# Patch stage reordered over three engines, and its last product moved into attention's first step

**Profile.** The page is one execution under the profiler, slowest core; times in us unless marked ns, Lnnn a source line. Parts: engine busy times, 40 slices in busy tenths (PEclk is TensorE's granted clock), DMA queues, the critical chain, the costliest instruction groups (busy, mean ns, idle before and its releaser), DMA issues.

```text
span 378.7 us, 9671 instructions
## 1 busy us (share of the span) xinstructions
PE 349.7 (92%) x3332; PEld 302.3 (80%) x3332; DVE 282.2 (75%) x570; ACT 192.0 (51%) x471; POOL 103.6 (27%) x176
## 2 busy tenths in 40 slices
PE   4989998898999999999994799999999999999991
PEld 3567666787788787878872599899999999999991
DVE  1857688998888888888899627438787887878860
ACT  1571355544555555555554145246565665656640
POOL 5542522122222222222000400423333425224221
PEclk9989999999999999999998699999999999999998
DMA  7471079900000000000002695955655647563100
GB/s 186 147 234 50 23 236 350 333 31 27 26 26 25 25 25 25 25 25 25 25 27 73 235 326 209 366 193 156 231 210 197 248 166 257 181 212 121 37 2 0
DMA packets 24346, 50.30 MB, mean 133 GB/s; under 512 B 2130, under 2 KB 14587, under 8 KB 24195
## 3 DMA queue, kind: packets, MB, share of 16 engines
q1 hardware_dynamic: 20699, 41.56, 32.8%
q0 software_dynamic: 2816, 7.64, 6.1%
q10 hardware_dynamic: 808, 0.79, 0.7%
HBM read 43.78 MB, written 6.62 MB: 133 GB/s over the span
## 4 chain that ended last, share of the span: by engine, by line
PE 77%; DVE 12%; DMA 5%; issue 2%; ACT 1%; SPq 0%; POOL 0%; DVEq 0%; POOLq 0%; ACTq 0%
PE bank L1060 20%; PE bank L1072 13%; PE bank L879 5%; PE bank L818 5%; PE bank L951 5%; PE bank L971 4%; PE bank L891 4%; PE bank L1085 4%; PE bank L1022 4%; DVE w_ring L1441 3%; PE bank L1029 3%; DVE smax L1434 3%; DMA rows_room<-token_rows,from_row 3%; PE bank L885 3%; PE bank L987 2%
## 5 line engine op out<-in xcount | busy, mean ns | idle before, releaser
L1060 PE MATMUL bank<-blkT,w_ring 128*128 128x128 f32 x704 | 83.6, 277 | 0.0
L1060 PEld LDWEIGHTS bank<-blkT,w_ring 128*128 128x128 f32 x704 | 82.0, 194 | 0.2
L766 ACT ACTIVATE rows_room<-bank,b1T 128x128 f32<-128x128 f32 x176 | 49.8, 366 | 27.8 <-PE bank L1060 27.8
L721 ACT ACTIVATE w_ring<-w_ring 114x456 f32<-114x456 f32 x64 | 36.3, 582 | 32.8 <-DVE w_ring L1441 32.7
L756 ACT ACTIVATE w_up<-experts 128x1024 fp32r x34 | 34.1, 1050 | 35.3 <-PE bank L1072 32.2
L561 POOL DMA_INDIRECT rows_room<-token_rows,from_row x22 | 22.6, 1027 | 78.7 <-DVE blk_out L1586 72.6
L1434 DVE TENSOR_REDUCE smax<-bank 114x4 f32<-114x456 f32 x64 | 38.6, 624 | 4.8 <-PE bank L971 4.5
L503 POOL TENSOR_TENSOR rs<-mv,eps 114x1 f32<-114x1 f32 (+2 forms) x23 | 4.4, 191 | 130.5 <-DVE mv L1526 98.7
L1573 DVE TENSOR_TENSOR w_low<-experts,w_up 128x1024 fp32r<-128x1024 f32 x34 | 40.0, 1218 | 0.1
L1072 PE MATMUL bank<-w_up,act_up 128*128 128x256 f32 x136 | 39.8, 293 | 0.0
L1441 DVE TENSOR_TENSOR w_ring<-bank,smax 114x456 f32<-114x456 f32 x64 | 38.5, 621 | 0.0
(11 more groups left out here) (177 smaller groups left out, 643.6 us busy)
## 6 DMA issues: line engine op xcount, KB each, us to landing
w_ring<-in_L_ffn_w_dram SPq DMA_DIRECT2D x22, 1024.0 KB, 5.1
experts<-in_L_ffn_w_dram SPq DMA_DIRECT2D x8, 1024.0 KB, 11.9
token_rows<-work SPq DMA_DIRECT2D x16, 228.0 KB
experts<-in_x_dram SPq DMA_DIRECT2D x3, 576.0 KB, 7.3
rows_room<-in_txt_dram SPq DMA_DIRECT2D x1, 1232.0 KB
attn_w<-in_L_ffn_b_dram SPq DMA_DIRECT2D x1, 1024.0 KB, 9.4
experts<-in_L_tok_W_proj_dram ACTq DMA_DIRECT2D x2, 384.0 KB, 5.6
experts<-in_L_attn_w_attn_dram SPq DMA_DIRECT2D x1, 768.0 KB, 4.7
```

Source lines behind the costliest of these rows:

```text
L721: act.activation(probs[:, g, :, :], probs[:, g, :, :], ACT.Exp, scale=float(DK) ** -0.5)\
L766: ins = act.activation(actT[:, par, c, :], bank[2 * par + c // 4][:, c % 4 * 128:(c % 4 + 1) * 128], ACT.Gelu, bias=b1T[:, bass.ds(e * FC ...
L1060: ins = pe.matmul(bank[2 * par + n][:, j * 128:(j + 1) * 128], w1_now[:, slot, c, f * 128:(f + 1) * 128], blkT[:, par, c, :], start=(c == ...
```

**Starting point.**

| | before |
|---|---|
| time, median of 3 runs (lowest, highest) | 380.45 us (380.0, 383.34) |
| profiled execution: its time, its span | 380.39 us, 378.7 us |
| busy share of the span: TensorE, VectorE, ScalarE, GpSimd | 92%, 75%, 51%, 27% |
| chain that ended last: TensorE, VectorE, DMA | 77%, 12%, 5% |
| granted TensorE clock at 10 to 20, 20 to 30, 30 to 40 us | 1.00, 0.83, 1.00 |
| TensorE busy in the same stretches | 9.19, 8.27, 9.75 us |
| start of attention's second step (its first score product) | 55.86 us |

**Reference program.**

```python
z = _layernorm(patches, ln1_g, ln1_b)              # 768 values per patch
z = einsum('bnp,pe->bne', z, W_proj) + b_proj      # 256 features
z = _layernorm(z, ln2_g, ln2_b)
h = concatenate([cls, z], 1) + pos_emb
h = concatenate([h, txt], axis=1)                  # 16 x 114 x 256
h = h + attention(_layernorm(h), w_attn, w_proj)   # 16 heads, causal
h = h + experts(_layernorm(h), gate_w, w1, b1, w2, b2)
```

**Change tried.** Sequence of TensorE in the patch stage: the first product is split in two halves with the fourth transpose between them; the sixth transpose writes banks 6 and 7 and waits for no eviction; fewer filler matmuls. VectorE evicts the sixth piece itself, after the first tile's statistics, and takes tile 2's statistics ahead of tile 1's last operation. GpSimd adds the position bias after all pieces are normalised. The class row is placed after tile 0. The last product (tile 5) is written to bank 6 in two halves inside attention's step 0, its bias and norm follow the softmax of that step on VectorE, and the V product of sequence 0 moves behind the scores.

```diff
+        def product_bank(t):
+            return 6 if t == TILES - 1 else 4 + t % 2
+        def patch_bank(w):
+            return 6 if w == G - 1 else 2 * (w % 2)
...
 # SyncE
-            sp.wait_ge(cls_done, 1)
-            sp.dma_start(rows[0:1, :, :], cls_pos[...]).then_inc(ld_txt, 16)
             for t in range(TILES):
                 place_tile(t)
+                if t == 0:
+                    sp.wait_ge(cls_done, 1)
+                    sp.dma_start(rows[0:1, :, :], cls_pos[...]).then_inc(ld_txt, 16)
...
 # GpSimd
             pool.wait_ge(ld_z, Z_LOADS)
-            add_ln2_b(0)
-            tile_rstd(0)
-            add_ln2_b(1)
-            add_ln2_b(2)
-            for t in range(1, TILES - 2):
+            pool.wait_ge(px_norm, G)
+            for u in range(WP):
+                add_ln2_b(u)
+            for t in range(TILES - 2):
                 tile_rstd(t)
...
             ln1_rstd(2)
-            tile_rstd(TILES - 1)
...
                     normalise(ahead, par)
+                if early(s, 1):
+                    tile_rstd(TILES - 1)
...
 # ScalarE
-            for w in range(G):
+            for w in range(G - 1):
                 patch_evict(w)
...
+            copy_xnT(1, 1)
             copy_v(0, 0)
-            copy_xnT(1, 1)
...
 # TensorE
             def patch_T(w):
                 pe.wait_ge(px_norm, w + 1)
-                if w >= 2:
+                if 2 <= w < G - 1:
                     pe.wait_ge(px_Tcopied, w - 1)
...
-            def patch_mm(t):
+            def patch_mm(t, passes=range(PC)):
                 a, u = t // WP, t % WP
-                pe.wait_ge(px_Tcopied, 2 * u + 2)
-                if t >= 2:
+                pe.wait_ge(px_Tcopied, min(2 * u + 2, G - 1))
+                if u == WP - 1:
+                    pe.wait_ge(last_Tcopied, 1)
+                if 2 <= t < TILES - 1:
                     pe.wait_ge(pz_biased, t - 1)
-                for c in range(PC):
+                for c in passes:
...
-            keep_awake(24)
+            keep_awake(21)
...
             patch_T(2)
-            keep_awake(4)
+            keep_awake(2)
             pe.wait_ge(ld_patch, PATCH_LOADS)
-            patch_mm(0)
+            patch_mm(0, range(0, PC // 2))
             patch_T(3)
+            patch_mm(0, range(PC // 2, PC))
             patch_T(4)
+            pe.wait_ge(pg_ready, 1)
             patch_T(5)
             patch_mm(1)
             patch_mm(2)
-            pe.wait_ge(pg_ready, 1)
             weight_T(0)
...
-            patch_mm(5)
             pe.wait_ge(wT_copied, 5)
...
             norm_T(0, 0)
-            pe.wait_ge(px_Tcopied, G)
-            project_qk(0, 0)
-            project_v(0, 0)
-            norm_T(1, 1)
-            pe.wait_ge(pz_biased, TILES)
+            pe.wait_ge(pz_biased, TILES - 1)
             for g in range(NG):
                 mask(g)
+            project_qk(0, 0)
+            norm_T(1, 1)
...
 # TensorE, attention(s, par), behind the scores
+                if early(s, 1):
+                    pe.wait_ge(xnT_copied, 2)
+                    project_v(0, 0)
...
                 if f is not None:
                     probs_T(0)
+                if early(s, 1):
+                    patch_mm(TILES - 1, range(0, PC // 2))
...
                     probs_T(1)
+                    if early(s, 1):
+                        patch_mm(TILES - 1, range(PC // 2, PC))
                     probs_T(2)
                     probs_T(3)
...
                     ins.then_inc(sums_ps, 1)
+                    if early(s, 1):
+                        pe.wait_ge(pz_biased, TILES)
...
 # VectorE
+            def last_evict():
+                w = G - 1
+                first = patch_bank(w)
+                dve.wait_ge(px_T, w + 1)
+                for c in range(PC):
+                    src = bank[first + c // 3][:, (c % 3) * R:(c % 3 + 1) * R]
+                    ins = dve.tensor_scalar(pxT[:, c, w // 2, :, w % 2, :].rearrange(...),
+                                            src.rearrange("p (a b h) -> p a h b", a=2, h=G),
+                                            pg[:, c // 2, 0, ...], pg[:, c // 2, 1, ...], ALU.mult, ALU.add)
+                ins.then_inc(last_Tcopied, 1)
...
             tile_stats(0)
+            last_evict()
+            dve.wait_ge(ld_z, Z_LOADS)
             tile_rows(0)
+            tile_stats(1)
             dve.wait_ge(ld_cls, 32)
             dve.tensor_tensor(cls_pos[:, 0, :], ...).then_inc(cls_done, 1)
-            for t in range(1, TILES - 2):
-                tile_stats(t)
-                tile_rows(t)
+            tile_stats(2)
+            tile_rows(1)
+            tile_rows(2)
+            tile_stats(3)
+            tile_rows(3)
...
             tile_stats(TILES - 2)
             ln1_norm(1)
+            ln1_statistics(2)
             tile_rows(TILES - 2)
-            ln1_statistics(2)
-            tile_stats(TILES - 1)
-            tile_rows(TILES - 1)
...
 # VectorE, attention(s, par)
                     subtract_largest(3)
+                    if early(s, 1):
+                        tile_stats(TILES - 1)
...
                 if isinstance(s, int) and s + LN1_EARLY < len(LN1_GROUPS):
                     ln1_statistics(s + LN1_EARLY)
...
                     dve.tensor_copy(probsT[:, 2, :, :, :], ...).then_inc(pT2_copied, 1)
+                if early(s, 1):
+                    tile_rows(TILES - 1)
```

More of the change, by code:

```diff
@@ L271, in fusion_program @@
         px_Tcopied = sem("px_Tcopied")
+        last_Tcopied = sem("last_Tcopied")
         pz_ps = sem("pz_ps")
@@ L405, in _ @@
             sp.dma_start(rows[T - S:T, :, :], txt.rearrange("b s e -> s b e")).then_inc(ld_txt, 16)
-            sp.wait_ge(cls_done, 1)
-            sp.dma_start(rows[0:1, :, :], cls_pos[:, 0:1, :].to_broadcast([1, B, E])).then_inc(ld_txt, 16)
             def place_tile(t):
@@ L418, in _ @@
                 place_tile(t)
+                if t == 0:
+                    sp.wait_ge(cls_done, 1)
+                    sp.dma_start(rows[0:1, :, :], cls_pos[:, 0:1, :].to_broadcast([1, B, E])).then_inc(ld_txt, 16)
             for a in range(2):
@@ L626, in patch_evict @@
             def patch_evict(w):
-                par = w % 2
+                first = patch_bank(w)
                 act.wait_ge(px_T, w + 1)
                 for c in range(PC):
-                    src = bank[2 * par + c // 3][:, (c % 3) * R:(c % 3 + 1) * R]
+                    src = bank[first + c // 3][:, (c % 3) * R:(c % 3 + 1) * R]
                     ins = act.activation(pxT[:, c, w // 2, :, w % 2, :].rearrange("p a (h b) -> p a h b", h=G),
@@ L802, in patch_T @@
             def patch_T(w):
-                par = w % 2
+                first = patch_bank(w)
                 pe.wait_ge(px_norm, w + 1)
-                if w >= 2:
+                if 2 <= w < G - 1:
                     pe.wait_ge(px_Tcopied, w - 1)
                 for c in range(PC):
-                    ins = pe.transpose(bank[2 * par + c // 3][:, (c % 3) * R:(c % 3 + 1) * R],
+                    ins = pe.transpose(bank[first + c // 3][:, (c % 3) * R:(c % 3 + 1) * R],
                                        pxn[:, w % 4, c * 128:(c + 1) * 128], ident[0:R, 0:R])
                 ins.then_inc(px_T, 1)
-            def patch_mm(t):
+            def patch_mm(t, passes=range(PC)):
                 a, u = t // WP, t % WP
-                pe.wait_ge(px_Tcopied, 2 * u + 2)
-                if t >= 2:
+                pe.wait_ge(px_Tcopied, min(2 * u + 2, G - 1))
+                if u == WP - 1:
+                    pe.wait_ge(last_Tcopied, 1)
+                if 2 <= t < TILES - 1:
                     pe.wait_ge(pz_biased, t - 1)
-                for c in range(PC):
-                    ins = pe.matmul(bank[4 + t % 2][0:R, 0:E],
+                for c in passes:
+                    ins = pe.matmul(bank[product_bank(t)][0:R, 0:E],
                                     pxT[:, c, u, a, :, :].rearrange("p v r -> p (v r)"), w_patch_sb[:, c, :],
                                     start=(c == 0), stop=(c == PC - 1))
-                ins.then_inc(pz_ps, 1)
+                if c == PC - 1:
+                    ins.then_inc(pz_ps, 1)
             def weight_T(g):
@@ L1166, in patch_norm @@
                                   ALU.subtract, ALU.mult).then_inc(px_norm, 1)
+            def last_evict():
+                w = G - 1
+                first = patch_bank(w)
+                dve.wait_ge(px_T, w + 1)
+                for c in range(PC):
+                    src = bank[first + c // 3][:, (c % 3) * R:(c % 3 + 1) * R]
+                    ins = dve.tensor_scalar(pxT[:, c, w // 2, :, w % 2, :].rearrange("p a (h b) -> p a h b", h=G),
+                                            src.rearrange("p (a b h) -> p a h b", a=2, h=G),
+                                            pg[:, c // 2, 0, c % 2:c % 2 + 1], pg[:, c // 2, 1, c % 2:c % 2 + 1],
+                                            ALU.mult, ALU.add)
```

(3 more changed lines are left out.)

**Forecast.** TensorE was taken to set the patch stage's pace, fed by VectorE's norms. 5.0 us gained ahead of attention less 4.7 us given back in its first step is 0.3 us of 380.45: 380.1 us, range 378.2 to 382.0.

**After the run.** The edit cost 0.59% of the run time.

The changed kernel took 384.07 us (median of 20 runs, 381.54 to 386.45) against 381.91 us for the kernel before (20 runs, 380.0 to 383.34): ratio 1.0059, 95% interval 1.0039 to 1.0078, so 2.2 us slower. The forecast was 380.1 us with a range to 382.0; the time lies above it.

The account below looks back on a forecast made before the run.

Parts of the forecast that it names:

- the two middle products: Patch stage: the two products behind the sixth transpose, 6.87 us together, to start about 1.9 us earlier and run faster.
- the same 1.73 us wait: Patch stage: TensorE idle 1.73 us before the sixth transpose, waiting for a ScalarE eviction; the change was to remove it.
- The 1.5 us for the clock: Patch stage: two products at full clock instead of 0.83, worth 6.87 - 2 x 2.7 = 1.5 us.
- 5.0 us earlier forecast: Ahead of attention: earlier products, full clock and the last product leaving the path start the first scores about 5.0 us earlier.
- without the gap I expect the clock to stay full: Patch stage: with TensorE's 1.73 us idle time gone, the granted clock stays full, worth 1.5 us.
- the sum: Whole kernel: 5.0 us gained ahead of attention less 4.7 us given back in its first step, net 0.3 us gained.
- its strongest way to the other side: Clock falls anyway, in the patch stage or TensorE's new 2.3 us wait in attention's first step: 1.5 us lost, about 381.7 us.
- everything behind step 0 keeps its pace: Behind attention's first step: no change in pace; the last tile's rows land well before their statistics.

Follow-up runs that it names:

- the patch order alone: Changed kernel's patch stage, but last product, its norm and sequence 0's V product put back ahead of attention: 378.82 us against 380.33 us for the kernel before, ratio 0.9952.
- the move alone: Kernel before with only the last patch product, its norm and sequence 0's V product moved into attention's first step: 384.89 us against 380.33 us, ratio 1.0149.
- the late start: Kernel before with 13 filler products on TensorE ahead of the masks of attention's first step: 385.39 us against 381.13 us, ratio 1.0107.

**Why the prediction was wrong.**

**The outcome and its cause.** The change costs 2.2 us (381.91 to 384.07 us) because the last patch product and its norm, moved into attention's first step, make that step 5.96 us longer (9.80 to 15.76 us from first to second scores in the chain), while attention starts only 3.50 us earlier (46.06 to 42.56 us). The difference, 2.46 us, is still there at the last scores (2.57 us, 196.65 to 199.22). With the patch order alone the kernel was faster than before (378.82 against 380.33 us, ratio 0.9952), and with the move alone slower (384.89 against 380.33 us, ratio 1.0149). That the move carries the loss is shown in whole times, and the traces of these two kernels agree: their last scores come 3.09 us earlier and 3.27 us later than before, and what follows takes 182.2 and 182.0 us, as before (182.05 us). The split below is shown in the traces alone.

**The patch stage: right.** The forecast was that the two middle products would start 1.9 us earlier and run at full clock. They started 2.1 us earlier (24.31 to 22.25 us) and ended at 27.9 us, where they ended at 31.2 us, with the clock at 1.00. One doubt came out behind it. Three profiled executions had the patch code of before up to this point, each with the same 1.73 us wait: in two the clock was 0.83 from 20 to 30 us, and in one (the kernel before with 13 filler products, matmuls whose result nobody uses, later on, ahead of the masks of step 0) it was 1.00. The 1.5 us for the clock are thus a gain against some executions of the kernel before, not all.

**The first scores: 5.0 us earlier forecast, 3.5 measured.** This is the step that failed: "without the gap I expect the clock to stay full". It did so where the old gap had been, but taking the last product away from the stretch ahead of attention opened a new one, and the sum put nothing for the clock behind it. TensorE waited 1.51 us for the first layer norm, and the first projection took 3.30 us. With five filler products in that wait the clock was 1.00, the projection took 1.79 us and the first scores came 5.0 us earlier than before, as forecast. The price of this fall is thus 1.5 us. It was not the same in each execution: of three with this code and no filler there, the clock fell in two; in the third the projection took 1.79 us too.

**Step 0: right up to the sums, short behind them.** The forecast was that VectorE would do bias, statistics and scaling of the last tile and three sequences' statistics ahead of the copy of the third group of probabilities, which TensorE needs and which would end 12.0 us after the scores; it ended 11.8 us after them. The sums started 12.28 us after the scores instead of 7.76, that is 4.5 us later. With the tile's norm put behind the copy, and nothing else, they started 9.8 us after them: VectorE's order alone makes 2.5 us, and TensorE's added work the other 2 us. Missing in the sum was the clock behind the 2.4 us wait: from the sums to the second scores it took 3.48 us instead of 2.04, 1.44 us more. The forecast had named this wait as its strongest way to the other side, but priced one fall, at 1.5 us (381.7 us), where there were two, 2.9 us together. With fillers in both waits the second scores came 0.5 us earlier than before: the sum 5.0 - 4.7 = 0.3 us was about right up to that point for a kernel whose clock does not fall.

The Trainium skill, TensorE: Matmul & The Clock Gate, What's actually happening, says that the gate sets the rate by how busy TensorE has been recently, at one of two rates, 1.2 and 2.4 GHz. The traces agree: the first projection took 3.30 us behind a wait of 1.51 us, and 1.79 us at a granted clock of 1.00 when that wait was filled.

**The forecast that everything behind step 0 keeps its pace: right in attention, open behind it.** From second to last scores the changed kernel takes 140.97 us (140.86 before). From the last scores to the end, called the expert stage here, it took 184.0 and 182.3 us in two profiled executions (182.05 before). But variants of it whose last scores came 0.4 and 0.7 us earlier than before (filler products in both waits; the last tile's norm behind the copy) took 2.5 and 3.3 us more by their medians, and the kernel before with 13 filler products ahead of the masks of step 0 took 4.3 us more with its last scores 1.1 us later. Their expert stages lasted 184.6 to 186.1 us. In two of the three, two things are seen in the traces: TensorE waits longer for rows gathered for the expert blocks (3.1 us with the waits filled, 4.6 us with the late start, 1.5 us before), and the granted clock from 20 to 30 us behind the last scores is lower (0.75 and 0.70, 0.88 before). What makes them so is not shown. Whether that stage depends on when attention ends, or scatters from program to program, stays open. It also leaves open how much of the 2.9 us of the two clock falls would be gained in whole time: with the waits filled the ratio to the kernel before was 1.0059, and that of the changed kernel was 1.0059 and, on a second chip, 1.0096, with intervals that overlap. A hint that the clock counts in whole time: of the twenty runs of the changed kernel the six with a mean granted clock of 0.978 or more had a median of 382.2 us, and the fourteen at 0.974 or less one of 384.3 us. That mean covers the expert stage as well, so it does not say which falls made the difference.

**The range.** It was drawn around a time before of 380.45 us from three runs; twenty runs gave 381.91 us, which is 1.5 us of the 4.0 us by which the time missed the forecast (384.07 against 380.1 us). The measured loss of 2.2 us, where a gain of 0.3 us was forecast, is the rest.

**What to carry to other kernels.**

Work moved off a path leaves a hole: ask what the engine does in it, and if that engine's clock follows its activity, price the stretch behind the hole at either rate. Work moved into another engine's program order goes behind what somebody waits for; here a norm ahead of a copy, instead of behind it, cost 2.5 us. Where a stage's length varies by several microseconds between programs with the same code in it, a gain of half a microsecond in the trace is no gain until whole runs show it.

**What the runs showed of the hardware.**

- The clock does not fall in each execution after the same wait of TensorE: behind 1.73 us of idling in the patch stage it was 0.83 from 20 to 30 us in two profiled executions and 1.00 in a third, with the same TensorE instructions up to there; behind the 1.5 us wait ahead of attention it fell in two of three. Behind the 2.4 us wait in attention's first step it fell in three of three (0.83 from 50 to 60 us).
- A GpSimd operation slows VectorE's beside it: the scaling of a tile took 0.81 us while GpSimd added the position bias (22.46 us in the changed kernel) and 0.50 us without it. The Trainium skill, SBUF — State Buffer, SBUF: two separate sides, says that the two share a pair of ports which one of them holds for a whole instruction; the 0.31 us are in line with that, though the trace does not show the ports. It cost little here: VectorE's eviction of the sixth piece came behind it, and TensorE waited 0.2 us for that.
- A late transfer held up another that had nothing to do with it but its place in the queue: loads issued 7 us later pushed a 228 KB store to 75.04 us, and VectorE waited 1.7 us for it, when its steps came early enough to meet it.
